# A graph kernel's edge-gate stage: unrolled engine programs, tabled targets, target features as two half-precision parts

## The edit

The loops over groups on ScalarE, VectorE and TensorE become straight programs. VectorE and TensorE load 8 window registers for the next group in the middle of the present one. The relative target of every edge (`dst - 128 * window`) is computed once into `step_rel`, from a table of windows that a DMA broadcasts to all partitions in the second layer and from target columns that ScalarE copies there. The projected target part is stored as two f16 parts (`node_parts`), divided by a power of two (`node_scale`) that the one-hots carry as their value; the transposed one-hots become bf16. The sums are then scaled by that power, which is taken out at the end, and `x` is doubled ahead of the stage rather than behind it.

```diff
 def phase_carry
+                sp.dma_start(mem.step_window[:], mem.step_rows[0:GROUPS, 0:STEPS].rearrange("(o g) s -> o g s", o=1)
+                             .broadcast_to([P, GROUPS, STEPS])).then_inc(mem.step_window_in, 16)
                 sp.wait_ge(across_in, 32)
...
+def registers_of(eng, name):
+    return [[eng.alloc_register(f"{name}{h}_{u}") for u in range(STEPS)] for h in range(2)]
+
+
+def load_windows(eng, mem, regs, group, kind):
+    start = group * ROW + kind * STEPS
+    eng.load(regs[group % 2], mem.steps[0:1, start:start + STEPS])
+    return [eng.snap(r, min_val=0, max_val=WINDOWS - 1) for r in regs[group % 2]]
...
 def phase_gate
-        into_t = mem.acc[:, 4 * STEPS:5 * STEPS, D:2 * D]
+        into_t = sb("into_t", [P, STEPS, P], BF16)
...
-                with act.Fori(0, n + 1) as g:
+                nc.scalar.activation(mem.x, mem.x, ACT.Copy, scale=2.0)
+                for g in range(n + 1):
...
-                with dve.Fori(0, n + 1) as g:
-                    w, t, w_before = step_registers(dve, mem, "s3_dve", g, windows=True, tiles=True, before=True)
+                regs = registers_of(dve, "s3_dve")
+                ahead = load_windows(dve, mem, regs, 0, 2)
+                for g in range(n + 1):
+                    w_before = ahead
...
                         dve.wait_ge(summed, j + 1)
-                        build_onehots(nc, mem, into, q, w, t).then_inc(onehots, 1)
+                        for u in steps_of(q):
+                            s = STEPS * g + u
+                            last = nc.vector.tensor_scalar(into[:, u, :], mem.column[:], mem.step_rel[:, s:s + 1],
+                                                           mem.node_scale[:, 0:1], ALU.is_equal, ALU.mult)
+                        last.then_inc(onehots, 1)
...
                         add_sums(q, 1)
 
+                        if q == 1 and g < n:
+                            ahead = load_windows(dve, mem, regs, g + 1, 2)
                         dve.wait_ge(log_made, j + 1)
...
-                with pe.Fori(0, n + 1) as g:
-                    (w,) = step_registers(pe, mem, "s3_pe", g, windows=True)
+                regs = registers_of(pe, "s3_pe")
+                ahead = load_windows(pe, mem, regs, 0, 0)
+                for g in range(n + 1):
+                    w = ahead
...
+                        if q == 1 and g < n:
+                            ahead = load_windows(pe, mem, regs, g + 1, 0)
                         pe.wait_ge(turned_copied, j + 1)
                         for i, u in enumerate(steps_of(q)):
-                            last = nc.tensor.matmul(z_ps[q % 2][:, i, 0:2 * D], into_t[:, u, :],
-                                                    window(mem.nodes[:, :, 0:2 * D], w[u]), start=False, stop=True)
+                            for e in range(2):
+                                last = nc.tensor.matmul(z_ps[q % 2][:, i, 0:2 * D], into_t[:, u, :],
+                                                        window(mem.node_parts[:, :, e, :], w[u]), start=False,
+                                                        stop=(e == 1))
...
 def layer1, copy_columns
+                    nc.scalar.activation(mem.step_rel[:, bass.ds(STEPS * g + u, 1)],
+                                         mem.dst_f[:, bass.ds(t[u], 1)], ACT.Copy)
...
 def layer2: the power of two, from the largest weights and bias
+                nc.vector.tensor_reduce(largest[:, 0:1], mem.w3[:, 0, :], AX.X, ALU.max, apply_absolute_value=True)
...
+                pool.partition_all_reduce(bound[:], largest[:], P, REDUCE_MAX).then_inc(bounded, 1)
...
 def layer3
+        def fine_part(dve, w):
+            dve.wait_ge(coarse, w + 1)
+            return nc.vector.scalar_tensor_tensor(mem.node_parts[:, w, 1, :], whole[:, w % 2, :], inverse,
+                                                  mem.node_parts[:, w, 0, :], ALU.mult,
+                                                  ALU.subtract).then_inc(fine, 1)
 
         def split(dve, w, sums):
 
-            nc.vector.tensor_tensor(window(mem.nodes[:, :, 0:2 * D], w), sums[:, 0:2 * D], mem.b3[:], ALU.add)
-            return nc.vector.tensor_copy(window(mem.acc[:, :, 0:2 * D], w), sums[:, 2 * D:4 * D])
+            if w >= 2:
+                dve.wait_ge(fine, w - 1)
+            nc.vector.tensor_tensor(whole[:, w % 2, :], sums[:, 0:2 * D], mem.b3[:], ALU.add).then_inc(joined, 1)
+            if w:
+                fine_part(dve, w - 1)
+            last = nc.vector.tensor_copy(mem.acc[:, w, 0:2 * D], sums[:, 2 * D:4 * D])
+            dve.wait_ge(joined, w + 1)
+            nc.vector.tensor_scalar(mem.node_parts[:, w, 0, :], whole[:, w % 2, :], inverse, None,
+                                    ALU.mult).then_inc(coarse, 1)
+            return last
```

More of the change, by code:

```diff
@@ L52 @@
 SLOPE = 0.2
+NODE_TOP = 16384.0
+EXPONENT = 0x7F800000
 SOFT_RANGE = 9.0
@@ L106, in __init__ @@
         self.b3 = sb("b3", [P, 2 * D])
+        self.node_scale = sb("node_scale", [P, 2])
         self.step_rows = nc.dram_tensor("step_rows", [GROUPS_MAX, ROW], I32).ap()
@@ L981, in _ @@
                 nc.vector.memset(mem.step_src[:, GROUPS * STEPS:], 0)
+                nc.vector.memset(mem.step_rel[:, GROUPS * STEPS:], FAR)
                 nc.vector.tensor_scalar(earlier[:], mem.column[:], mem.lane[:], None, ALU.is_lt)
@@ L1442, in layer1 @@
     mem.steps = mem.ctx.enter_context(nc.sbuf_tensor("steps", [1, GROUPS_MAX * ROW], I32))
+    mem.step_rel = mem.ctx.enter_context(nc.sbuf_tensor("step_rel", [P, (GROUPS + 1) * STEPS], F32))
+    mem.step_window = mem.ctx.enter_context(nc.sbuf_tensor("step_window", [P, GROUPS, STEPS], I32))
+    (mem.step_window_in,) = sems(nc, mem.ctx, "step_window_in")
     phase_carry(nc, mem)
@@ L1582, in layer2 @@
         norm = sb("norm", [P, 2])
+        largest = sb("largest", [P, 2])
+        bound = sb("bound", [P, 2])
+        (largest_made, bounded) = sems(nc, ctx, "l2_largest_made", "l2_bounded")
         link, tanh_made, squared, total_made, reduced, root_made = sems(
@@ L1604, in layer2 @@
         tanhs, squares = mem.nodes[:, 0:WINDOWS, 0:D], mem.acc[:, :, 0:D]
+        bound_i, power_i = bound[:, 0:1].bitcast(I32), mem.node_scale[:, 0:1].bitcast(I32)
         with nc.Block() as block:
@@ L1617, in _ @@
                 nc.vector.tensor_scalar(real[:], mem.window_base[:], mem.lane[:], float(NODES), ALU.add, ALU.is_lt)
+                nc.vector.tensor_reduce(largest[:, 0:1], mem.w3[:, 0, :], AX.X, ALU.max, apply_absolute_value=True)
+                nc.vector.tensor_reduce(largest[:, 1:2], mem.b3[:], AX.X, ALU.max,
+                                        apply_absolute_value=True).then_inc(largest_made, 1)
                 dve.wait_ge(squared, 1)
@@ L1628, in _ @@
                 dve.wait_ge(link, 6)
+                dve.wait_ge(bounded, 1)
+                nc.vector.scalar_tensor_tensor(bound[:, 0:1], bound[:, 0:1], float(D), bound[:, 1:2],
+                                               ALU.mult, ALU.add).then_inc(bounded, 1)
+                dve.wait_ge(bounded, 2)
+                nc.vector.tensor_scalar(bound[:, 0:1], bound[:, 0:1], 1.0 / NODE_TOP, 1.0,
+                                        ALU.mult, ALU.max).then_inc(bounded, 1)
+                dve.wait_ge(bounded, 3)
+                nc.vector.tensor_scalar(power_i, bound_i, EXPONENT, None, ALU.bitwise_and).then_inc(bounded, 1)
+                dve.wait_ge(bounded, 4)
+                nc.vector.reciprocal(mem.node_scale[:, 1:2], mem.node_scale[:, 0:1]).then_inc(bounded, 1)
+                dve.wait_ge(bounded, 5)
             @block.gpsimd
             def _(pool):
+                pool.wait_ge(largest_made, 1)
+                pool.partition_all_reduce(bound[:], largest[:], P, REDUCE_MAX).then_inc(bounded, 1)
                 pool.wait_ge(total_made, 1)
@@ L1644, in layer3 @@
     with ExitStack() as ctx:
-        mem.hold(ctx, "l3", nodes=True, acc=True)
-        link, negated, stored = sems(nc, ctx, "l3_link", "l3_negated", "l3_stored")
-        def split(dve, w, sums):
-            nc.vector.tensor_tensor(window(mem.nodes[:, :, 0:2 * D], w), sums[:, 0:2 * D], mem.b3[:], ALU.add)
-            return nc.vector.tensor_copy(window(mem.acc[:, :, 0:2 * D], w), sums[:, 2 * D:4 * D])
+        mem.hold(ctx, "l3", acc=True)
+        mem.node_parts = ctx.enter_context(nc.sbuf_tensor("l3_node_parts", [P, WINDOWS, 2, 2 * D], F16))
+        whole = ctx.enter_context(nc.sbuf_tensor("l3_whole", [P, 2, 2 * D], F32))
+        link, negated, stored, joined, coarse, fine = sems(nc, ctx, *(
+            "l3_" + n for n in ("link", "negated", "stored", "joined", "coarse", "fine")))
+        inverse = mem.node_scale[:, 1:2]
+        def fine_part(dve, w):
[3 more added lines that the diff above has]
+                                                  ALU.subtract).then_inc(fine, 1)
+        def split(dve, w, sums):
+            if w >= 2:
[8 more added lines that the diff above has]
+            return last
```

(10 more changed lines are left out.)

## The computation

```python
src, dst = edge_index[0], edge_index[1]
z = jnp.concatenate([x[dst], x[src], edge_attr], axis=-1)
gate = jax.nn.sigmoid(z @ W_f + b_f)
core = jax.nn.softplus(z @ W_s + b_s)
agg = jax.ops.segment_sum(gate * core, dst, num_segments=x.shape[0])
x = _layernorm(x + (x + agg))
```

## Baseline

| | us |
|---|---|
| Time, median of 3 runs (range) | 4477.27 (4474.95 to 4480.15) |
| The profiled execution's own time | 4495.31 |
| Its span | 4493.5 |
| Busy, TensorE matmul | 3082.6 (69%) |
| Busy, VectorE | 2539.2 (57%) |
| Busy, GpSimd | 1792.3 (40%) |
| Busy, ScalarE | 1652.1 (37%) |
| 3200 to 3600 us, in the gate stage: TensorE / VectorE / ScalarE / GpSimd busy of 400 us | 375.75 / 342.07 / 331.59 / 274.28 |

### Its profile

How to read it: one execution, slowest core, us unless ns; L and a number is a source line. 1 busy time by engine, 2 the same in 40 slices (tenths; PEclk the granted TensorE clock), 3 DMA queues, 4 the chain that set the end, 5 groups by cost and what they waited for, 6 DMA issues and landing times. The chain is left out here.

```text
span 4493.5 us, 82551 instructions
## 1 busy us (share of the span) xinstructions
PE 3082.6 (69%) x27344; PEld 2611.3 (58%) x27345; DVE 2539.2 (57%) x5498; ACT 1652.1 (37%) x3736; POOL 1792.3 (40%) x1756
## 2 busy tenths in 40 slices
PE   0021000888887825999996379845999999999995
PEld 0011000778886814888886268742777777777774
DVE  3068999655664655000002501154888888888888
ACT  0011000444443415500001100031888888888885
POOL 1017777777775000000000000000766666666663
PEclk9965555999998967999998699967999999999998
DMA  9955433333333233444442479803444444444444
GB/s 332 430 218 166 122 122 117 104 119 119 119 120 101 107 76 122 157 172 172 173 172 74 118 239 318 282 1 95 136 135 134 134 136 134 135 134 134 136 134 97
DMA packets 359271, 679.22 MB, mean 151 GB/s; under 512 B 68902, under 2 KB 270928, under 8 KB 344320
## 3 DMA queue, kind: packets, MB, share of 16 engines
q1 hardware_dynamic: 260190, 323.01, 23.6%
q10 hardware_dynamic: 27394, 234.37, 13.6%
q0 software_dynamic: 71456, 118.57, 10.0%
HBM read 536.86 MB, written 138.88 MB: 150 GB/s over the span
## 5 line engine op out<-in xcount | busy, mean ns | idle before, releaser
L1289 POOL DMA_INDIRECT s_rows<-b_rows,step_src x888 | 891.0, 1003 | 410.6 <-issue 237.6
L706 POOL DMA_INDIRECT blocks<-b_value,b_place x831 | 849.5, 1022 | 271.2 <-issue 251.8
L915 PE MATMUL s1n_sums_ps<-weigh_pieces,s1n_blocks 128*128 128x258 f16 x5700 | 649.0, 275 | 137.8 <-DMA s1n_blocks<-blocks 123.6
L766 PE MATMUL b_sums_ps<-m_pieces,b_turned 128*128 128x128 bf16 x8550 | 490.1, 220 | 365.2 <-DVE x_one L695 365.2
L739 ACT ACTIVATE b_turned<-b_turned_ps 128x1024 bf16<-128x1024 bf16 x399 | 336.3, 952 | 984.5 <-PE b_turned_ps L753 781.5
L766 PEld LDWEIGHTS b_sums_ps<-m_pieces,b_turned 128*128 128x128 bf16 x8550 | 483.2, 98 | 365.3 <-issue 365.3
L915 PEld LDWEIGHTS s1n_sums_ps<-weigh_pieces,s1n_blocks 128*128 128x128 bf16 x5700 | 559.4, 98 | 227.3 <-DVEq L1504 123.0
L695 DVE TENSOR_TENSOR x_one<-x_one,b_sums_ps 128x512 f32<-128x512 f32 (+1 forms) x741 | 478.0, 668 | 332.1 <-PE b_sums_ps L766 332.1
L1404 PE MATMUL s_z_ps<-l_nodes,l_acc 128*128 x1776 | 500.6, 404 | 38.3 <-ACT l_acc L1318 0.3
L1389 PE MATMUL s_z_ps<-w,s_edge 128*128 128x256 f32 x1776 | 468.3, 386 | 73.0 <-issue 40.3
L438 ACT ACTIVATE xt<-p_turned 128x128 f32<-128x128 f32 (+2 forms) x200 | 71.4, 358 | 1069.2 <-PE p_turned L413 1067.0
(11 more groups left out here) (222 smaller groups left out, 4019.9 us busy)
## 6 DMA issues: line engine op xcount, KB each, us to landing
blocks<-zeros ACTq DMA_DIRECT2D x57, 1600.0 KB, 39.1
b_blocks<-blocks ACTq DMA_DIRECT2D x57, 1600.0 KB
s1n_blocks<-blocks SPq DMA_DIRECT2D x114, 800.0 KB, 6.0
s_edge<-edge_attr SPq DMA_DIRECT2D x888, 64.0 KB, 2.0
b_keys<-key_rows SPq DMA_DIRECT2D x104, 512.0 KB, 3.8
s_blocks<-blocks SPq DMA_DIRECT2D x57, 800.0 KB, 6.5
s_blocks<-blocks ACTq DMA_DIRECT2D x57, 800.0 KB, 8.6
s_rows<-b_rows,step_src POOLq DMA_INDIRECT x888
```

What stands on the lines that cost most here:

```text
L706: pool.indirect_dma_start(flat, bass.IndirectOffsetOnAxis(ap=place[:, t:t + 1], axis=0), value[:, t:t + 1], None).then_inc(placed[b % 4], 16)
L766: last = nc.tensor.matmul(sums_ps[n % SUM_BANKS][:, i, :], turned[:, j % 2, k, :], pieces[:, w, e, :], start=(e == 0), stop=(e == PIECES - 1))
L915: last = nc.tensor.matmul(sums_ps[j % SUM_SLOTS][:], blocks[:, j % BLOCK_SLOTS, k, :], pieces[:, k, e, :], start=(k == 0 and e == 0), stop ...
L1289: pool.indirect_dma_start(rows[:, u, :], None, mem.b_rows, bass.IndirectOffsetOnAxis(ap=mem.step_src[:, STEPS * g + u:STEPS * g + u + 1], ...
```

## Measured

Run time went down by 3.1%.

The changed kernel takes 4337.9 us (median of 4 runs, 4336.14 to 4340.27) against 4478.71 us before on the same chip: a ratio of 0.9687, 95% interval 0.967 to 0.9704, or 140.8 us less. The two traces differ by more (spans of 4493.5 and 4334.3 us), because the profiled execution of before was itself 16.6 us above its median; most of that excess lies ahead of the last layer, whose projection starts at 3058.1 us before and at 3042.9 us after. So stages are compared by their own lengths.

What follows compares the result with a forecast made beforehand. The prediction took pass-end stops and nearly level engines as the bound, then GpSimd's gathers at 10.2 us a group. 4477 - 165 (gate stage) + 19 (projection) + 25 (window table) + 2 (small operations) = 4358 us, 8 in 10 between 4300 and 4425.

Steps and rivals of the forecast that it cites:

- The gate stage's saving: Gate stage: a group of four batches takes 10.2 us instead of 11.69, over about 111 passes, saving 165 us.
- The floor: Gate stage: GpSimd bounds a group next, eight gathers of 1003 ns plus 0.27 us issue each, 10.2 us.
- the stop: Gate stage, each pass's end: branch and loading 24 registers take 1.61 us of 11.69 us with nothing running.
- four engines within a few per cent of one another: Gate stage before: TensorE looks like the limit, but four engines run within a few per cent of one another.
- The register load on VectorE: Gate stage: 8 registers a group, loaded in the second batch, still cost 0.2 to 0.4 us; VectorE needs 10.1 us.
- TensorE's target products: Gate stage: 1776 half-precision products at 111 ns take about 197 us, against 500.6 us; TensorE drops behind VectorE.
- The projection: Projection: VectorE's operations per window double to four; a window grows from 1.02 to about 1.4 us, adding 19 us over 50.
- The window table: Broadcast on queue 1: 14080 32-byte packets at 65 ns hold sixteen engines 57 us ahead of a store; 25 us counted.
- The way to slower: Gate stage: instruction fetch holds batches to 3.0 us; stage 1332 us instead of 1298, kernel about 4557 us; slower given 0.05.

## Looking back

### Why the time fell as far as it did, and what the prediction missed

**The main cause.** Two limits lay one upon the other in the gate stage, whose every pass makes one group of four batches, and the change removes both: the stop at each loop pass's end, 1.61 us on VectorE, and TensorE's f32 target products, with which its batches follow one another at 2.77 us, before within a pass, and throughout once the programs are written out. Next below both lies the pace of GpSimd's gathers. The timeline of the kernel before, VectorE's one-hots and TensorE's edge products up to a pass's end:

```profile
3606.30 0.59 DVE L791 TENSOR_SCALAR s_into<-column,window_base,dst_f 128x128 f32<-128x128 f32 x2
...
3607.03 1.03 PE L1389 MATMUL s_z_ps<-w,s_edge 128*128 128x256 f32 x4
...
3608.89 0.60 DVE L791 TENSOR_SCALAR s_into<-column,window_base,dst_f 128x128 f32<-128x128 f32 x2
...
3609.80 1.03 PE L1389 MATMUL s_z_ps<-w,s_edge 128*128 128x256 f32 x4
...
3613.11 1.12 PE L1389 MATMUL s_z_ps<-w,s_edge 128*128 128x256 f32 x4 [0.38 <-issue]
```

While VectorE stood for its 1.61 us, TensorE finished the batch in which it had fallen behind, and stood only 0.38 us. So neither half could give its full worth by itself, and the runs show it. With the programs written out but the target part in f32 the kernel took 4413.0 us, 69 us under before. With the half-precision parts but all three loops it took 4470.0 us, 11 us under before. With both it takes 4337.9 us, 141 us less: 61 us come only from doing both. Of the loops, VectorE's alone put back gave 4468.6 us, those of TensorE and ScalarE 4409.6 us, ScalarE's alone 4337.1 us.

**The gate stage's saving.** Forecast was a group of 10.2 us in place of 11.69, 165 us in all. Measured: 159.7 us. The floor is the one forecast, GpSimd's gathers, at 1.28 us each (313 in 400 us): with one gather of eight left out the stage took 53 us less and the kernel 4288.0 us, and VectorE had no idle time left in the stretch looked at. The way down to that floor was told less well. The prediction put all that a pass takes beyond four VectorE batches down to the stop, but 4 x 2.44 + 1.61 is 11.37 us, not 11.69. Most of the other 0.32 us VectorE waited for TensorE, as between 3606.30 and 3608.89 above, 2.59 us in place of 2.44; that these waits are for TensorE's sums is read from the order of the code. The half-precision parts with all loops kept brought a pass to 11.43 us and the stage 30 us down. Nor were four engines within a few per cent of one another: a group needed 11.1 us of TensorE, 10.2 us of GpSimd and 9.8 us of VectorE. Neither slip changed the sum, which goes straight to GpSimd's 10.2 us.

**The register load on VectorE.** Forecast was 0.2 to 0.4 us a group. It cost nothing that the trace shows: the operation behind it waited 0.7 us for issue in 1000 us. So VectorE's own floor is 9.8 us a group, not 10.1. It changed no sum, as GpSimd's 10.2 us lay above both.

**TensorE's target products.** Forecast was 197 us of busy time, at 111 ns each; the trace has 304.2 us. In the timeline four of them hold TensorE from 3601.51 to 3602.01 us, where the next edge products begin, 125 ns each; the larger figure counts overlapping ends. TensorE dropped behind VectorE as forecast, but by little: its batch takes 2.39 us (edge products at 3602.01 and 3604.40 us) against 2.44.

**The projection.** Forecast 19 us more, measured 14.3: a window takes 1.32 us, not 1.4, since the last of its four operations holds VectorE only 0.26 us (3052.06 to 3052.32).

**The window table: the step that failed.** The prediction charged its 14080 short packets with queue 1's average of 65 ns each, 57 us on sixteen engines, and let 25 us of that delay a store. The trace of after has the transfer landed 10.8 us after its issue (the last figure of its row among the DMA issues):

```profile
step_window<-step_rows SPq DMA_DIRECT2D x1, 440.0 KB, 10.8
```

It was issued at 1637.91 us and so had landed by 1648.7 us, and the store was issued only at 1662.31 us. From the head of that phase to the first operation behind the store took 50.8 us before (1643.74 to 1694.51) and 48.5 us after (1637.23 to 1685.77). The table delays nothing. Both parts of the term were wrong: the price, as the average belonged to packets of 323.01 MB / 260190 = 1.2 KB and these of 32 bytes took at most 12 ns of an engine each (16 x 10.8 us / 14080), and the overlap, as 24 us lie between the two issues. This term, with 5 us of the projection, is most of the 20 us between forecast (4358) and result: without those 25 + 5 us the sum would be 4328, and with the stage's saving 5 us smaller 4333; the 5 us left to 4337.9 were not traced.

**The way to slower.** The prediction's strongest way to a slower kernel, that the straight programs would have to wait for their instructions, did not come about. The Trainium skill, in "Runtime: NRT & Kernel Launch", section "Instruction fetch mechanics", says that the sequencer fetches the next page of a program while it executes the present one. This trace agrees: from 3200 to 4200 us VectorE waited 0.7 us for issue and TensorE's matmuls 0.4 us, and VectorE's batches follow at 2.44 us.

### What to carry to other kernels

Where several engines are tied batch by batch, price a change by the next limit under the present one: here one half of the change gave 69 us, the other 11, both 141, because either alone ran into what the other removes, and then GpSimd stopped both at 10.2 us a group. A stop at a loop's end on one engine of such a ring costs, a pass, about its length less what the next limit had left idle anyway. Here GpSimd's 10.2 us a group left VectorE's 9.8 us about 0.4 us; VectorE's stop of 1.57 us cost 127 us over 111 passes, 1.14 us each, and TensorE's of 1.07 us cost 68 us, 0.6 us each. Stops that fall together count once: all loops put back cost 130 us, hardly more than VectorE's alone. Do not price small packets by a queue's average without looking at its packets' size.

### What the runs showed of the hardware that was not expected

A loop without register loads cost nothing on ScalarE. At a pass's end TensorE's loop with 8 registers stopped 1.07 to 1.26 us and VectorE's with 24 stopped 1.57 us, so the stop did not grow in proportion to the registers; and 8 registers loaded in the middle of VectorE's straight program cost nothing. As each figure is of another engine, the engine's share and the registers' are not told apart, and which share of the stop is the load, the branch or the address arithmetic was not tried either. The Trainium skill, in "Runtime: NRT & Kernel Launch", section "Instruction fetch mechanics", puts the runtime's own register loads (`TENSOR_LOAD`) at about 200 ns a register, which would be 4.8 us for 24 (an estimate from that page). The loads here are the kernel's own and read SBUF, so the case is another one: the whole stop with 24 registers measures 1.57 us, at most 65 ns a register.

A broadcast of 14080 packets of 32 bytes landed in 10.8 us: with sixteen engines that is at most 16 x 10.8 / 14080 = 12 ns of an engine for each.
